# Grouped attention: one maximum over 1024 keys, two banks for the exponentials' scores, and a reordered conv

## The edit

In the grouped attention the four shared banks become one tensor. From the third group on (`EARLY` is 2) VectorE reduces two neighbouring banks with one instruction and the combination of the two halves becomes a copy; all four shared banks are a ring for the first stage's scores. The exponentials' scores have a ring of two banks, the mix moves to a bank of its own among the others, and two filler products at the start of the loop are left out. In the conv, filler products come before and between the transposes, and the first half of the tokens is computed tap by tap over the three channel tiles, high weights first, low weights last. Lines of the diff that are blank are left out.

```diff
--- before.py
+++ after.py
@@ -387,32 +387,55 @@
 
         @block.tensor
         def _(pe):
+            def products(h, m, s, parts, first, last_one):
+                w = slice(m * P, (m + 1) * P)
+                for k in range(dk):
+                    x = ln.columns(k, h * HALF, HALF, TAP[s] - 1)
+                    for n, (a, b) in enumerate(parts):
+                        last = pe.matmul(conv_ps[(h * M3 + m) % 4][:, :].rearrange("p (i t) -> p i t", t=P),
+                                         (conv_hi, conv_lo)[a][:, s, k, w], x[b], start=(first and k == 0 and n == 0),
+                                         stop=(last_one and k == dk - 1 and n == len(parts) - 1))
+                return last
             pe.wait_ge(consts_ready, 2)
+            keep_running(pe, core, conv_ps[0], 34)
             for i in range(4):
                 ln.tensor_turn(pe, i)
+                keep_running(pe, core, conv_ps[0], 2)
             pe.wait_ge(halo_xn_ready, 1)
             for k in range(dk):
                 last = pe.transpose(halo_ps[:, k * HALO:(k + 1) * HALO], halo_xn[:, k * P:(k + 1) * P],
                                     core.ident[0:HALO, 0:HALO])
             last.then_inc(halo_turned, 1)
-            turns_before = {(0, 2): 4, (1, 0): 5, (1, 1): 6, (1, 2): 7}
-            for u, (h, m) in enumerate(units):
-                if u >= 4:
-                    pe.wait_ge(qkv_lo_ready, u - 3)
+            keep_running(pe, core, conv_ps[0], 3)
+            turns_before = {(1, 1): 4, (1, 2): 5, (2, 0): 6, (2, 1): 7}
+            pe.wait_ge(ln.lo_ready, 4)
+            for s in range(TAPS):
+                pe.wait_ge(conv_hi_ready, dk * (s + 1))
+                if s == 1:
+                    pe.wait_ge(halo_lo_ready, 1)
+                for m in range(M3):
+                    if (s, m) in turns_before:
+                        ln.tensor_turn(pe, turns_before[s, m])
+                    products(0, m, s, ((0, 1), (0, 0)), s == 0, False)
+            pe.wait_ge(conv_lo_ready, dk * TAPS)
+            for m in range(M3):
                 for s in range(TAPS):
-                    if s == 1:
-                        pe.wait_ge(halo_lo_ready, 1)
-                    if (u, s) in turns_before:
-                        ln.tensor_turn(pe, turns_before[u, s])
-                    pe.wait_ge(ln.lo_ready, 4 if h == 0 else tiles)
-                    for k in range(dk):
-                        pe.wait_ge(conv_lo_ready, s * dk + k + 1)
-                        w = slice(m * P, (m + 1) * P)
-                        last = parts_matmul(pe, conv_ps[u % 4][:, :].rearrange("p (i t) -> p i t", t=P),
-                                            (conv_hi[:, s, k, w], conv_lo[:, s, k, w]),
-                                            ln.columns(k, h * HALF, HALF, TAP[s] - 1),
-                                            start=(s == 0 and k == 0), stop=(s == TAPS - 1 and k == dk - 1))
+                    last = products(0, m, s, ((1, 0),), False, s == TAPS - 1)
+                last.then_inc(convolved, 1)
+            pe.wait_ge(ln.lo_ready, tiles)
+            for m in range(M3):
+                if M3 + m >= 4:
+                    pe.wait_ge(qkv_lo_ready, m)
+                for s in range(TAPS):
+                    last = products(1, m, s, ((1, 0), (0, 1), (0, 0)), s == 0, s == TAPS - 1)
                 last.then_inc(convolved, 1)
             keep_running(pe, core, core.banks[0], 6)
 
@@ -1184,9 +1207,9 @@
 
     bank_a, bank_b = [*core.banks], [scope.enter_context(nc.psum_tensor(f"g_b{i}", [P, HALF], F32)) for i in range(4)]
     out_ps, q_ps, v_ps = bank_b[0:2], bank_b[2], bank_b[3]
-    pick_ps = [v_ps, q_ps, v_ps, q_ps, v_ps, q_ps] + [bank_a[3], q_ps] * 3
-    S_ps, mix_ps = bank_a[0:3], bank_a[3]
-    E_ps, turn_ps = bank_b[0:3], bank_b[3]
+    pick_ps = [v_ps, q_ps, v_ps, q_ps, v_ps, q_ps] + [out_ps[0], q_ps] * 3
+    S_ps = bank_a
+    E_ps, mix_ps, turn_ps = bank_b[0:2], bank_b[2], bank_b[3]
 
     ln = LayerNorm(core, scope, "g", 0, bank_a, first=4, count=4)
     columns = lambda k, half: ln.columns(k, HALF, HALF) if half else (first_xT[0][:, k, :], first_xT[1][:, k, :])
@@ -1205,7 +1228,7 @@
     bias = lambda w: core.bias_cols[:, 24 + w:25 + w]
     tokens = lambda h: slice(h * HALF, (h + 1) * HALF)
 
-    UNITS, QUAD, RING = tiles, 4, 3
+    UNITS, QUAD, RING, S_BANKS = tiles, 4, 2, 4
 
     LEAD, PICK_AT = 9, (0, 1, 3, 5, 6)
     SLOTS = 3 * QUAD
@@ -1216,6 +1239,10 @@
     FIRST = len(first_scores)
     scores = first_scores + [(n, j, h) for n in range(GROUPS) for j in range(PER) for h in range(2) if n >= EARLY or h]
     ended = [max(m for m, (g, _, _) in enumerate(scores) if g == n) + 1 for n in range(GROUPS)]
+    SINGLES = 2 * EARLY * PER
+    maxima_with = lambda m: m + 1 if m < SINGLES else SINGLES + (m - SINGLES) // 2 + 1
     SCALE = 0.25 * LN2
     prob = sb("prob", [P, SLOTS, HALF])
     neg_max = sb("neg_max", [P, 2, PER])
@@ -1362,9 +1389,9 @@
                     pe.wait_ge(ln.lo_ready, 4)
                 if j == 0:
                     pe.wait_ge(op_ready, 4 + KEY_PICKS.index((h, g // 2)) + 1)
-                if m >= RING:
-                    pe.wait_ge(part_ready, m - RING + 1)
-                pe.matmul(S_ps[m % RING][:, :], q_op[op_rows(g), j, g // 2, :],
+                if m >= S_BANKS:
+                    pe.wait_ge(part_ready, maxima_with(m - S_BANKS))
+                pe.matmul(S_ps[m % S_BANKS][:, :], q_op[op_rows(g), j, g // 2, :],
                           k_op[op_rows(g), g // 2, tokens(h)], start=True, stop=True).then_inc(scored, 1)
 
             def turn_maxima(n):
@@ -1439,9 +1466,9 @@
                 m = t + FIRST
                 if m < len(scores):
                     score(m)
-                if t < LEAD:
-                    keep_running(pe, core, E_ps[0], 0 if t in PICK_AT else 1)
+                if 2 <= t < LEAD:
+                    keep_running(pe, core, E_ps[1], 0 if t in PICK_AT else 1)
                 if t in PICK_AT:
                     pick_keys(3 + PICK_AT.index(t))
                 if t == 1:
@@ -1567,21 +1594,31 @@
 
             def maximum(m):
                 n, j, h = scores[m]
+                if m >= SINGLES and not h:
+                    return
                 dve.wait_ge(scored, m + 1)
-                dve.tensor_reduce(neg_part[:, n, j, h:h + 1], S_ps[m % RING][:, :], AX_X, ALU.max, negate=True)\
-                   .then_inc(part_ready, 1)
+                if m < SINGLES:
+                    dve.tensor_reduce(neg_part[:, n, j, h:h + 1], S_ps[m % S_BANKS][:, :], AX_X, ALU.max, negate=True)\
+                       .then_inc(part_ready, 1)
+                else:
+                    b0 = (m - 1) % S_BANKS
+                    dve.tensor_reduce(neg_part[:, n, j, 0:1], core.four_banks[:, b0:b0 + 2, :].rearrange("p b t -> p (b t)"),
+                                      AX_X, ALU.max, negate=True).then_inc(part_ready, 1)
 
             def both_halves(n):
-                dve.wait_ge(part_ready, ended[n])
+                dve.wait_ge(part_ready, maxima_with(ended[n] - 1))
                 if n >= 2:
                     dve.wait_ge(max_turned, n - 1)
+                    dve.tensor_copy(max_parts[:, n % 2, 0, :], neg_part[:, n, :, 0]).then_inc(min_ready, 2)
+                    return
                 halves = [neg_part[:, n, :, h] for h in range(2)]
                 dve.tensor_tensor(neg_max[:, n % 2, :], *halves, ALU.min).then_inc(min_ready, 1)
                 dve.tensor_tensor(max_parts[:, n % 2, 0, :], *halves, ALU.min).then_inc(min_ready, 1)
 
             def low_part(n):
                 dve.wait_ge(min_ready, 2 * n + 2)
-                dve.tensor_tensor(max_parts[:, n % 2, 1, :], neg_max[:, n % 2, :], max_parts[:, n % 2, 0, :].bitcast(F32),
+                whole = neg_max[:, n % 2, :] if n < EARLY else neg_part[:, n, :, 0]
+                dve.tensor_tensor(max_parts[:, n % 2, 1, :], whole, max_parts[:, n % 2, 0, :].bitcast(F32),
                                   ALU.subtract).then_inc(max_ready, 1)
 
             def sums(n):
@@ -1763,7 +1800,8 @@
         gqa_loaded = [core.lasting_sem(f"gqa_loaded{s}") for s in range(3)]
         stored = core.lasting_sem("stored")
         banks = ctx.enter_context(ExitStack())
-        core.banks = [banks.enter_context(nc.psum_tensor(f"bank{i}", [P, HALF], F32)) for i in range(4)]
+        core.four_banks = banks.enter_context(nc.psum_tensor("banks", [P, 4, HALF], F32))
+        core.banks = [core.four_banks[:, i, :] for i in range(4)]
         with ExitStack() as a:
             t = lambda name, shape: a.enter_context(nc.sbuf_tensor(name, shape, F32R))
             wa = {"qkv_hi": t("qkv_hi", [P, 3, 1024]), "qkv_lo": t("qkv_lo", [P, 3, 1024]),
```

## The computation

```python
x = x + attn_a(layernorm(x))      # conv of 3 taps, 512 -> 384, then causal attention in blocks of 128
x = x + ffn(layernorm(x))
x = x + attn_b(layernorm(x))
x = x + ffn(layernorm(x))

x = conv_general_dilated(inputs, conv_w, (1,), 'SAME') + conv_b         # in attn_a
# in attn_b: 32 heads of 16, 8 key/value heads, 4 query heads to each
attn = einsum('bhqd,bhkd->bhqk', q, k * scale)
m = max(attn, axis=-1); p = exp2(attn - m); attn = p / sum(p)
out = einsum('bhqk,bhkd->bhqd', attn, v)
```

## Where the time went without the edit

| | |
|---|---|
| median of 3 executions | 432.27 us (430.7 to 443.83) |
| profiled execution: time, span | 431.8 us, 430.0 us |
| spans of the cores | 424.1 to 430.0 us |
| TensorE matmuls busy | 391.2 us (91%) |
| VectorE busy | 251.4 us (58%) |
| ScalarE busy | 193.9 us (45%) |
| conv products on TensorE begin | 18.55 us |
| score maxima on VectorE (line 1571) | 329.5 to 384.5 us |
| exponentials on ScalarE (line 1540) | 350.3 to 396.8 us |

### Profiler output for the unedited kernel

The page is one execution under the profiler, slowest core; times in us unless marked ns, Lnnn a source line. Parts: engine busy times, 40 slices in busy tenths (PEclk is TensorE's granted clock), DMA queues, the critical chain, the costliest instruction groups (busy, mean ns, idle before and its releaser), DMA issues. The chain is left out here.

```text
span 430.0 us, 6248 instructions; the slowest of 8 cores (424.1 to 430.0 us)
## 1 busy us (share of the span) xinstructions
PE 391.2 (91%) x2178; PEld 275.3 (64%) x2178; DVE 251.4 (58%) x738; ACT 193.9 (45%) x524; POOL 113.9 (26%) x111
## 2 busy tenths in 40 slices
PE   0799999989999989678799999999999999999896
PEld 0588777766677766556588788887786543443652
DVE  3845601886666676777944254465485778981230
ACT  0712001138788767763723122133244377887320
POOL 0743700923333333205934100000080000110000
PEclk9999999999999999999989999999999989999999
DMA  8960000650000000003100000000030000000000
GB/s 204 304 205 0 0 2 0 202 204 2 1 2 2 1 2 2 1 2 117 30 0 0 2 1 2 0 0 2 0 123 1 0 0 2 2 0 0 2 2 24
DMA packets 9343, 15.52 MB, mean 36 GB/s; under 512 B 1104, under 2 KB 4688, under 8 KB 9312
## 3 DMA queue, kind: packets, MB, share of 16 engines
q1 hardware_dynamic: 8992, 14.56, 11.0%
q10 hardware_dynamic: 320, 0.56, 0.5%
HBM read 14.86 MB, written 0.26 MB: 35 GB/s over the span
## 5 line engine op out<-in xcount | busy, mean ns | idle before, releaser
L615 ACT ACTIVATE a_prob<-a_prob,a_neg_max 128x128 f32<-128x128 f32 x128 | 49.8, 391 | 34.5 <-DVE a_neg_max L680 34.5
L504 POOL TENSOR_TENSOR a_prob<-a_prob,a_row_inv 128x512 f32<-128x512 f32 x32 | 33.3, 1041 | 64.4 <-DVE a_row_inv L687 64.4
L1571 DVE TENSOR_REDUCE g_neg_part<-bank 128x1 f32<-128x512 f32 x64 | 42.0, 686 | 8.9 <-PE bank L1367 8.3
L1540 ACT ACTIVATE g_prob<-g_b 128x512 f32<-128x512 f32 x64 | 34.2, 600 | 7.2 <-PE g_b L1390 6.9
L979 ACT COPY f_h_sb<-f_up 128x512 f32<-128x512 f32 x16 | 9.4, 587 | 52.9 <-PE f_up L28 52.9
L680 DVE CUSTOM_DVE_ANT_0 a_prob<-bank,a_mask 128x128 f32<-128x128 f32 x128 | 29.2, 286 | 4.1 <-PE bank L532 4.1
L26 PE MATMUL c_conv<-c_ln_xT_hi,conv_lo 128*128 128x512 f32 x72 | 30.0, 417 | 0.9 <-DVE c_ln_xT_lo L210 0.9
L27 PE MATMUL c_conv<-c_ln_xT_lo,conv_hi 128*128 128x512 f32 x72 | 29.5, 410 | 0.0
L28 PE MATMUL c_conv<-c_ln_xT_hi,conv_hi 128*128 128x512 f32 x72 | 29.3, 407 | 0.0
L1367 PE MATMUL bank<-g_k_op,g_q_op 64*128 64x512 f32 x64 | 26.7, 473 | 0.3 <-DVE g_neg_part L1571 0.3
L542 PE MATMUL a_T<-ident,a_prob 128*128 128x128 f32 x128 | 19.8, 277 | 7.2 <-ACT a_probT L623 6.4
(11 more groups left out here) (298 smaller groups left out, 959.3 us busy)
## 6 DMA issues: line engine op xcount, KB each, us to landing
raw<-in_conv_w SPq DMA_DIRECT2D x3, 768.0 KB, 13.0
raw<-in_AT SPq DMA_DIRECT2D x1, 2048.0 KB, 11.7
raw<-in_Bm SPq DMA_DIRECT2D x1, 2048.0 KB, 16.6
x<-in_x SPq DMA_DIRECT2D x6, 256.0 KB, 13.0
gqa_raw<-in_qwT SPq DMA_DIRECT2D x1, 1024.0 KB, 6.9
b_ow<-in_owT SPq DMA_DIRECT2D x1, 1024.0 KB, 5.4
x<-in_x ACTq DMA_DIRECT2D x2, 256.0 KB, 6.0
raw<-in_wq SPq DMA_DIRECT2D x1, 512.0 KB, 11.3
```

The lines of the kernel that those rows point to most:

```text
L504: pool.tensor_tensor(p, p, bcast(row_inv[:, n, :], P), ALU.mult).then_inc(prob_ready, 1)
L615: last = act.activation(p, p, ACT.Exp, bias=neg_max[:, n, j:j + 1], scale=-1.0, accum_out=row_sum[:, n, j:j + 1])
L1540: act.activation(prob[:, e % SLOTS, :], E_ps[e % RING][:, :], ACT.Exp, scale=SCALE).then_inc(exp_ready, 1)
L1571: dve.tensor_reduce(neg_part[:, n, j, h:h + 1], S_ps[m % RING][:, :], AX_X, ALU.max, negate=True)\
```

## Forecast, written ahead of the run

The prediction took the TensorE-ScalarE loop through the exponentials' score banks, not VectorE, to hold the attention's period. Its sum was 432.3 + 8 - 3 - 0.5 = 437 us, eight times in ten 427 to 445 us.

## Measured

Run time went up by 3.6%.

The kernel takes 447.11 us (median of 4 executions, 446.23 to 448.07) where the kernel before takes 432.12 us (median of 4 executions): 1.036 of it, 95% interval 1.032 to 1.040. It is slower by 15.0 us.

A forecast was written before the change was run, and what follows sets the result against it.

The forecast's parts named there:

- VectorE does not hold the period of a head group: Grouped attention: period still 5.78 us after VectorE's last reduction, against 5.81; the TensorE-ScalarE loop is as long by itself.
- the wide maximum saves nothing: Grouped attention: 48 reductions become 24, saving VectorE about 4 us in all, none of it on the chain.
- two banks lengthen the loop between TensorE and ScalarE: Exponentials' scores in grouped attention: period 6.9 us for 5.8, over some 7.5 periods, +8 us.
- The step that was mis-sized: Exponentials with two banks: one more, about 0.5 us, uncovered after each of a period's two mixing groups.
- more idling lowers TensorE's clock: Grouped attention: worse case in which more TensorE idling lowers its clock in this stage, giving over 442 us.
- the conv gives 3 us: Conv: TensorE kept busy beforehand saves 2.5 us in the first products, perhaps 0.5 us in the transposes ahead.
- a fourth bank for the first maxima gives 0.5 us: Start of the grouped attention: a fourth bank for the first maxima gives about 0.5 us.
- The slow first products: Conv: first eleven products take 0.63 us for 0.40 us; keeping TensorE busy before them saves 2.5 us.

The follow-up runs named there:

- the repeat: The changed kernel as it is, run again on a second chip against the kernel before: 447.10 us for 431.18 us, ratio 1.036.

## Afterwards

### Why the prediction was right in direction and wrong in size

The forecast was 437 us, 4.7 us more than before, with a range of 427 to 445 us; measured were 447.1 us, 15.0 us more. The main cause is that the exponentials' scores lost their third bank: with that bank taken away and nothing else changed, the median span of four cores (4 to 7, whose clock was undisturbed on the chip of that run) went from 427.0 to 443.6 us, 16.6 us more. Part of that is a longer loop between TensorE and ScalarE and part is TensorE's clock, which falls to half late in the stage.

- That VectorE does not hold the period of a head group, so that the wide maximum saves nothing: right. With all maxima narrow again in the changed kernel, two periods took 14.49 us, with wide ones 14.47 us.
- That two banks lengthen the loop between TensorE and ScalarE: right in mechanism, too small in size. The estimate was a period of 6.9 us for 5.8, times 7.5, so 8 us. Measured were 7.24 us, and from the first to the last exponential 57.5 us where TensorE's clock did not fall late, for 45.9 us: 11.6 us. The step that was mis-sized counts only the waits: one exponential more, about 0.5 us, uncovered after each of the two groups of mixing products. The waits came out near that, though as three and not two, 1.8 to 2.0 us a period for 0.76 us before, 1.0 to 1.2 us more. But five exponentials that ran in one go in 2.56 us now come as three and two and take 2.87 us, 0.3 us more a period. That this is because each key score now waits for the exponential two before it is argued from the code. And the stage has 8 periods and not 7.5. The idle time of ScalarE before its exponentials went from 7.2 to 21.6 us, the half clock included.
- That more idling lowers TensorE's clock: named as a worse case over 442 us and left out of the sum. That was the larger error, and the step that failed. In the slowest core of both profiles of the changed kernel the clock was at half for about 20 us from about 395 us on. With spare score products added that keep the clock at 1.00 there, and no other change, the kernel takes 439.86 us for 447.10 us, so the late fall costs 7.2 us. One trace gives nearly the same: the slowest core took 62.0 us from first to last exponential and 36.1 us from there to its end, a core of the same execution without the late fall 57.5 and 33.8 us, 6.8 us less. The device time is that of the slowest of 8 cores, and the fall differs from core to core (mean clock 0.964 to 0.988), so the metric takes the worst of it: the median span of cores 4 to 7 lost only 4.9 us (441.5 to 436.6).
- That the conv gives 3 us: the forecast took the slowest core for all. With the conv changed alone those four cores gained 1.6 us and the device time 3.2 us. The slow first products, which are gone with it, were on five of eight cores only; a core without them still gained 1.4 us, having lost a wait of 1.06 us for VectorE. Even on a slow core 2.5 us was too much for these products: eleven that start 0.43 us apart, for 0.24 us later, are 2.1 us.
- That a fourth bank for the first maxima gives 0.5 us: not seen. From the last conv product to the first exponential both traces take 277.1 us.

The sum with measured terms: -1.6 to -3.2 us for the conv, +11.6 us for the period and +7.2 us for the clock give +15.6 to +17.2 us, against 15.0 us measured first and 15.9 us (431.18 to 447.10) in the repeat. The terms come from different cores and chips, so they agree only to a microsecond or two.

The clock's late fall is not an accident of the chip: two chips showed it, and so did the kernel before when it was given two banks. What TensorE did before it fell can be read in the trace. From 360 us on, while the first stage's score products ran beside the key scores, the clock was at 1.00 with the long period too. In the changed kernel these products ended at about 387 us on the slowest core, TensorE was left with a key score, a wait for ScalarE, and the mixing products, and some 8 us later the clock was at 0.50. With score products going on it stayed at 1.00 on all eight cores. The longest wait of TensorE in the 5 us before the fall was 0.89 us, so no long pause brought it down. The rest is open. The same pattern of work does not always bring the fall: one core of eight in one profile of the changed kernel and three of eight in the other kept 1.00, the first with a wait of 0.89 us as well. Nor do the first stage's products always keep the clock: between 345 and 360 us it fell on all eight cores of the changed kernel while they ran, and with the spare products one core had half the clock from 350 to nearly 370 us. The Trainium skill ("TensorE: Matmul & The Clock Gate", Part 1) describes a gate that takes half of the clock's pulses away by how busy the engine has lately been. The granted 0.50 and its return to 1.00 in the next stage agree.

### What to carry to other kernels

Before a buffer is taken from a ring, lay out one full period with both engines' starts and ends and the large blocks of work in it: here the third bank hid most of the mixing products, and without it a period of 5.8 us became 7.2 us, while the relief went to VectorE, which was 97% busy (9.74 of 10 us, 360 to 370 us in the kernel before) but stood beside a loop just as long. Test such a suspicion on a stretch in which the busy engine has nothing to do. When a change gives TensorE more idle time, put the half clock into the sum; where half of its rows lie idle, products beside the critical ones can keep the clock (7.2 us here), while fillers over all rows ahead of the critical products in the queue kept it and still cost more than they brought (18.9 us here). When the first rows of a gain come from one core, look at the others: here five of eight had the slow products that were to go.

### What was not expected of the hardware

- The clock fell to half (1.2 GHz for 2.4) in the middle of a loop in which no wait of TensorE was longer than 0.89 us, and stayed there for 20 us; one core of the same execution with such waits kept 1.00.
- Added products made the kernel faster: 13 further products of 64 rows, beside the key scores, took the time from 447.10 to 439.86 us.
- Cores with the same program fell at different times and for different lengths: mean clocks from 0.960 to 0.988 in one execution of the changed kernel, spans from 436.3 to 444.9 us.
